# Attention scores from paired 64-row stacks in a one-layer vision tower

## The diff under test

Each of the two stacks now holds two heads: head 2j at partitions 0 to 55 and head 2j+1 at partitions 64 to 119, with two more rows each for the maximum. The depth falls from four parts to three (low times low is left out), and the zeros between are gone. The products for two heads stand next to each other in TensorE's queue, one with rows from partition 0, the other from partition 64, into two banks. The relative block is added in four products of 64 rows instead of two of 128. A unit of scores is now two heads and one block of keys instead of one head and two blocks. A group's load is 12 DMAs of 64 KB instead of 8 of 128 KB.

```diff
-SPLIT = 4 * D
+SIDE = P // 2
+GP = GH // 2
+SPLIT = 3 * D
 ALIBI = 2 * (NT - 1)
-MROW = P - 2
-Q_PARTS, K_PARTS = (0, 1, 0, 1), (0, 0, 1, 1)
+MROW = SPLIT + ALIBI
+DEPTH = MROW + 2
+Q_PARTS, K_PARTS = (0, 1, 0), (0, 0, 1)
...
-        q_stack = sb("q_stack", [P, NG, GH, T], F32R)
-        quarter = q_stack.rearrange("p g h t -> p g (h t)")
+        stacks = sb("stacks", [P, 2, NG, GP, T], F32R)
+        q_stack, k_stack = stacks[:, 0, :, :, :], stacks[:, 1, :, :, :]
...
        # load_stacks
-                    sp.dma_start(stack[i * D:(i + 1) * D, g, :, :].bitcast(F32),
-                                 src.rearrange("(h d) t -> d h t", d=D)).then_inc(stack_loaded[g].sem, 16)
+                    for side in range(2):
+                        at = side * SIDE + i * D
+                        sp.dma_start(stack[at:at + D, g, :, :].bitcast(F32),
+                                     src.rearrange("(h s d) t -> s d h t", s=2, d=D)[side]
+                                     ).then_inc(stack_loaded[g].sem, 16)
...
        # max_products
-            g, t, hd = n // 16, n % 16 // GH, n % GH
+            if n % 2:
+                return
+            g, t, pair = n // 16, n % 16 // GH, n % GH // 2
...
-            pe.wait_ge(s_done.sem, s_done.at(b, n - since))
-            pe.matmul(psS[k % 3][:, :], q_stack[0:MROW, g, hd, t * P:(t + 1) * P],
-                      k_stack[0:MROW, g, hd, :], start=True, stop=True).then_inc(s_full.sem, 1)
+            pe.wait_ge(s_done.sem, s_done.at(b, n + 1 - since))
+            for side in range(2):
+                deep = slice(side * SIDE, side * SIDE + MROW)
+                pe.matmul(psS[(k + side) % 3][:, :], q_stack[deep, g, pair, t * P:(t + 1) * P],
+                          k_stack[deep, g, pair, :], start=True, stop=True).then_inc(s_full.sem, 1)
...
-                    pool.memset(q_stack[SPLIT:P, :, :, :].bitcast(F32), 0.0).then_inc(cleared[0], 1)
-                    pool.wait_ge(cleared[0], 1)
-                    pool.memset(k_stack[SPLIT:P, :, :, :].bitcast(F32), 0.0).then_inc(cleared[1], 1)
...
        # TensorE, "scores"
-                            for i in range(2):
-                                s, out_bank = 2 * half + i, psP[(2 * k + i) % 3]
-
-                                pe.wait_ge(p_done.sem, p_done.at(b, 2 * n + i - since(2 * k + i)))
-                                pe.matmul(out_bank[:, s * P:(s + 1) * P], ident16[:, :], rel_block[:, :],
-                                          start=True, stop=True)
-                            for i in range(2):
-                                s, out_bank = 2 * half + i, psP[(2 * k + i) % 3]
-                                pe.matmul(out_bank[:, :], k_stack[:, g, hd, s * P:(s + 1) * P],
-                                          q_stack[:, g, hd, :], start=False, stop=True,
+                            banks = [psP[(2 * k + i) % 3] for i in range(2)]
+                            for turn in range(2):
+                                for side in range(2):
+                                    half = slice(side * SIDE, (side + 1) * SIDE)
+                                    if turn == 0:
+                                        pe.wait_ge(p_done.sem, p_done.at(b, 2 * n + side - since(2 * k + side)))
+                                    pe.matmul(banks[side][:, s * P:(s + 1) * P], ident_fold[half, turn, :],
+                                              rel_fold[half, turn, :], start=(turn == 0), stop=(turn == 1))
+                            for side in range(2):
+                                deep = slice(side * SIDE, side * SIDE + DEPTH)
+                                pe.matmul(banks[side][:, :], k_stack[deep, g, pair, s * P:(s + 1) * P],
+                                          q_stack[deep, g, pair, :], start=False, stop=True,
                                           skip_group_check=True).then_inc(p_full.sem, 1)
```

More of the change, by code:

```diff
@@ L218, in tower @@
         w2_raw = h_and_ln.rearrange("p i t c -> p (i t) c")
-        q_stack = sb("q_stack", [P, NG, GH, T], F32R)
-        quarter = q_stack.rearrange("p g h t -> p g (h t)")
+        stacks = sb("stacks", [P, 2, NG, GP, T], F32R)
+        q_stack, k_stack = stacks[:, 0, :, :, :], stacks[:, 1, :, :, :]
+        quarter = stacks.rearrange("p w g h t -> p (w g h t)").rearrange("p (q n) -> p q n", q=4)
         w1_first = [quarter[:, i, :].rearrange("p (c n) -> p c n", c=CH) for i in range(2)]
@@ L236, in tower @@
         ones = tk("ones", [P, P], BF16)
-        ident16 = tk("ident16", [P, P], BF16)
+        ident_fold = tk("ident_fold", [P, 2, P], BF16)
         rel = tk("rel", [P, 2 * T - P], F32)
-        rel_block = tk("rel_block", [P, P], BF16)
+        rel_fold = tk("rel_fold", [P, 2, P], BF16)
         numbers = tk("numbers", [P, E], F32)
@@ L243, in tower @@
         run = tk("run", [P, E], BF16)
-        k_stack = tk("k_stack", [P, NG, GH, T], F32R)
         residual = tk("residual", [P, NB * NT, C], F32)
@@ L247, in tower @@
         rows_placed = sem("rows_placed")
-        cleared = [sem("q_cleared"), sem("k_cleared")]
-        stack_loaded = [signal(f"stack_loaded{g}", 1, 16 * 8) for g in range(NG)]
+        stack_loaded = [signal(f"stack_loaded{g}", 1, 16 * 2 * 2 * len(Q_PARTS)) for g in range(NG)]
         s_full, s_done = signal("s_full", NA), signal("s_done", NA)
@@ L310, in tower @@
             before32 = em("before32", [P, P], F32)
-            rel_block32 = em("rel_block32", [P, P], F32)
+            rel_fold32 = em("rel_fold32", [P, 2, P], F32)
+            ident_fold32 = em("ident_fold32", [P, 2, P], F32)
             rows32 = em("rows32", [8, 2, T], F32)
@@ L383, in tower @@
                 (before32[:, :], earlier),
-                (rel_block32[:, :], relative_block),
+                *[(fold[side * SIDE:(side + 1) * SIDE, :, :], src.rearrange("(j k) n -> k j n", j=2))
+                  for fold, src in ((rel_fold32, relative_block), (ident_fold32, identity)) for side in range(2)],
                 (rel[:, :], relative),
@@ L413, in constant_rows @@
                         sp.wait_ge(later_loaded, 16 * len(later_loads))
[L414 to L422, removed]
+                        for which, stack in ((0, q_stack), (1, k_stack)):
+                            for side in range(2):
+                                at = side * SIDE + SPLIT
+                                sp.dma_start(stack[at:at + ALIBI + 2, :, :, :].rearrange("p g h t -> p (g h) t")
+                                             .bitcast(F32),
+                                             rows32[:, which, :].unsqueeze(1).to_broadcast([ALIBI + 2, H // 2, T])
+                                             ).then_inc(rows_placed, 16)
                     def body(b, steps):
@@ L462, in _ @@
                                    empty[:, :, 0:C]).then_inc(scattered, 16)
-                    pool.wait_ge(cleared[1], 1)
                     def low_qkv():
@@ L705, in _ @@
                     dve.tensor_copy(before[:, :], before32[:, :])
-                    dve.tensor_copy(ident16[:, :], ident[:, :])
-                    dve.tensor_copy(rel_block[:, :], rel_block32[:, :])
+                    dve.tensor_copy(ident_fold[:, :, :], ident_fold32[:, :, :])
+                    dve.tensor_copy(rel_fold[:, :, :], rel_fold32[:, :, :])
                     dve.wait_ge(turned, 2)
@@ L817, in body @@
                             for hd in range(GH):
-                                sp.dma_start(q_stack[MROW:MROW + 2, n, hd, :].bitcast(F32),
+                                at = hd % 2 * SIDE + MROW
+                                sp.dma_start(q_stack[at:at + 2, n, hd // 2, :].bitcast(F32),
                                              m_rows[hd:hd + 1, :, :].bitcast(F32)).then_inc(m_loaded.sem, 16)
@@ L849, in body @@
                         if what == "max":
-                            max_products(pe, b, n, k, since(k))
+                            max_products(pe, b, n, k, since(k + 1))
                         elif what == "rows":
@@ L859, in body @@
                         elif what == "scores":
-                            g, half, hd = n // 8, n % 8 // GH, n % GH
+                            g, s, pair = n // 8, 2 * (n % 8 // GH) + n % 2, n % GH // 2
                             if n % 8 == 0:
                                 pe.wait_ge(m_loaded.sem, m_loaded.at(b, g))
-                            for i in range(2):
-                                s, out_bank = 2 * half + i, psP[(2 * k + i) % 3]
-                                pe.wait_ge(p_done.sem, p_done.at(b, 2 * n + i - since(2 * k + i)))
-                                pe.matmul(out_bank[:, s * P:(s + 1) * P], ident16[:, :], rel_block[:, :],
-                                          start=True, stop=True)
-                            for i in range(2):
-                                s, out_bank = 2 * half + i, psP[(2 * k + i) % 3]
-                                pe.matmul(out_bank[:, :], k_stack[:, g, hd, s * P:(s + 1) * P],
```

(16 more changed lines are left out.)

## The computation

```python
h = einsum('bhid,oi,od->bho', x, weighted_sum, weight)      # 4 x 512 x 256
q, k, v = split(layernorm(h) @ W_qkv + b_qkv)               # 16 heads, D = 16
scores = einsum('bhtd,bhsd->bhts', q, k) / sqrt(D) + slopes[:, None, None] * minimum(s - t, 0)
h = h + (softmax(scores) @ v) @ W_proj + b_proj
# then top-2 routing to 8 experts, gelu(x @ W1 + b1) @ W2 + b2, weighted and added back
```

## The kernel as it stood

| what | value |
|---|---|
| time, median of 3 runs | 735.06 us (734.28 to 740.69) |
| span of the profiled execution | 742.4 us |
| PE busy | 605.5 us (82%) |
| DVE busy | 411.1 us (55%) |
| ACT busy | 317.1 us (43%) |
| attention alone | roughly 160 to 450 us of the span |
| 210 to 350 us: PE, DVE, ACT busy | 126.94, 89.17, 78.79 us of 140 |

### Profiler output for the unedited kernel

How to read it: one execution, slowest core, us unless ns; L and a number is a source line. 1 busy time by engine, 2 the same in 40 slices (tenths; PEclk the granted TensorE clock), 3 DMA queues, 4 the chain that set the end, 5 groups by cost and what they waited for, 6 DMA issues and landing times. The chain is left out here.

```text
span 742.4 us, 12283 instructions
## 1 busy us (share of the span) xinstructions
PE 605.5 (82%) x3613; PEld 433.0 (58%) x3613; DVE 411.1 (55%) x1042; ACT 317.1 (43%) x564; POOL 268.0 (36%) x216
## 2 busy tenths in 40 slices
PE   2889994779989987998979988606898898898892
PEld 2879984545445443454435532405787787787782
DVE  5535452577657575676646651212666666666642
ACT  2134341327656545555646556203335335334340
POOL 7334531321100222020500240540584584584533
PEclk9979998679999999899989989856999999999997
DMA  8746579540393045613273000132335535535122
GB/s 263 167 151 215 211 171 195 145 171 2 59 115 59 30 82 103 95 35 57 79 90 57 29 28 3 54 113 72 111 68 135 156 64 134 156 64 134 44 30 28
DMA packets 49711, 73.79 MB, mean 99 GB/s; under 512 B 6520, under 2 KB 31443, under 8 KB 49680
## 3 DMA queue, kind: packets, MB, share of 16 engines
q1 hardware_dynamic: 38640, 57.12, 33.2%
q0 software_dynamic: 6288, 7.77, 6.3%
q10 hardware_dynamic: 4752, 8.52, 3.3%
HBM read 50.09 MB, written 23.72 MB: 99 GB/s over the span
## 5 line engine op out<-in xcount | busy, mean ns | idle before, releaser
L281 DVE CUSTOM_DVE_ANT_0 masked<-bank,rel 128x512 bf16<-128x512 f32 x256 | 168.5, 688 | 86.8 <-PE bank L272 84.0
L964 ACT ACTIVATE probs<-bank 128x512 f32<-128x512 f32 x256 | 138.8, 594 | 108.6 <-PE bank L873 103.7
L272 PE MATMUL bank<-k_stack,q_stack 126*128 126x512 f32 x256 | 111.0, 467 | 21.3 <-DMA k_stack<-parts 13.4
L1364 DVE TENSOR_TENSOR hidden<-act_raw,hidden 128x512 fp32r<-128x512 f32 x64 | 84.0, 1323 | 79.7 <-ACT hidden L1333 79.7
L272 PEld LDWEIGHTS bank<-k_stack,q_stack 126*128 126x128 f32 x256 | 51.4, 202 | 77.6 <-DVE top_score L281 46.1
L873 PE MATMUL bank<-q_stack,k_stack 128*128 128x512 f32 x256 | 94.3, 450 | 0.0
L1325 ACT ACTIVATE act_raw<-bank,b1T 128x512 f32<-128x512 f32 x64 | 43.8, 688 | 112.7 <-DVE hidden L1364 86.1
L1413 POOL DMA_INDIRECT out_dram<-given,taken x32 | 57.0, 1782 | 89.3 <-DVE given L1377 82.0
L1146 POOL TENSOR_TENSOR m_rows<-m_raw,m_rows 4x512 fp32r<-4x512 f32 x16 | 20.4, 1272 | 146.5 <-ACT m_raw L956 146.5
L886 PE MATMUL bank<-probs,v_aug 128*32 128x512 f32 x512 | 72.5, 642 | 0.0
L1174 POOL DMA_INDIRECT slots<-rows,slot_at x32 | 31.8, 992 | 55.7 <-DVE slot_at L1055 47.2
(11 more groups left out here) (166 smaller groups left out, 1288.3 us busy)
## 6 DMA issues: line engine op xcount, KB each, us to landing
x_tiles_in<-in_x_dram SPq DMA_DIRECT2D x16, 512.0 KB, 4.4
parts<-qk_part ACTq DMA_DIRECT2D x32, 256.0 KB, 2.3
q_stack<-parts SPq DMA_DIRECT2D x64, 128.0 KB, 4.1
k_stack<-parts SPq DMA_DIRECT2D x64, 128.0 KB, 6.0
x_tiles_in<-in_L_ffn_W_dram SPq DMA_DIRECT2D x8, 1024.0 KB, 5.0
h_and_ln<-in_L_ffn_W_dram SPq DMA_DIRECT2D x8, 1024.0 KB, 7.5
slots<-empty SPq DMA_DIRECT2D x8, 520.0 KB, 6.1
taken<-slots SPq DMA_DIRECT2D x8, 520.0 KB, 3.8
```

The source lines that it names most:

```text
L272: pe.matmul(psS[k % 3][:, :], q_stack[0:MROW, g, hd, t * P:(t + 1) * P], k_stack[0:MROW, g, hd, :], start=True, stop=True).then_inc(s_full ...
L281: dve.tensor_tensor_reduce(masked[k % 3][:, :], psS[k % 3][:, :], rel[:, first:first + T], 1.0, LOWEST, ALU.add, ALU.max, top_score[g % 2] ...
L964: act.activation(probs[n // GH % 2][:, hd, i, :], psP[(2 * k + i) % 3][:, :], ACT.Exp, scale=slope[g * GH + hd]).then_inc(p_done.sem, 1)
L1364: dve.tensor_tensor(hidden[1][:, k, :], act_raw[k % 2][:, :], hidden[0][:, k, :], ALU.subtract).then_inc(h_low.sem, 1)
```

## Forecast, written ahead of the run

The prediction took TensorE to set the pace in the attention stage. From 735 us it took 32 saved by pairing and added 8 for the stack loads, about 711 us, with a range of 692 to 736 us.

## On the chip

New time over old: 0.971, so faster.

The changed kernel took 715.92 us (715.08 to 718.27, 4 runs), the kernel before, beside it, 737.88 us (734.28 to 742.45). The ratio is 0.971, 95% interval 0.965 to 0.976. The profiled execution of after has a span of 716.5 us, 25.9 us less than that of before. A run's time is about 1.8 us longer than its span; so the profiled execution of before is some 6 us longer than its median run, that of after some 2 us, and lengths of stages taken from the two profiles add up to 26 us where the medians differ by 22.

A forecast was written before the change was run, and what follows sets the result against it.

The forecast's parts named there:

- 32 us off the attention for pairing: Attention stage: two units take about 3.0 us instead of 3.51, 0.5 us times 64, 32 us saved.
- 8 us for the loads: Attention's stack loads: twelve issues of 64 KB instead of eight of 128 KB, less time to hide in; 8 us added.
- The halves overlap: Attention, TensorE: paired large products run together, eight costing like four, some 1.1 us less per two units; relative block unchanged.
- Two units in 3.0 us: Attention: TensorE needs about 2.4 us, VectorE 2.45 plus other work; with less look-ahead, about 3.0 us instead of 3.51.
- A term left at nothing: Attention: a lower granted TensorE clock, from a less full array, was named only as a risk; no us in the sum.
- strongest way to the other side: Attention: halves run one after the other, or TensorE's clock is granted lower; slower by over 1% had chance 0.14.
- The cleared rows at the start are off the path: Kernel start: the clearing of rows was claimed not to affect the time; no us in the sum.
- The other side: Attention without overlap: extra small products and lost look-ahead add 0.4 us per two units, 26 us; about 762 us, slower chance 0.14.

## Review

### Why the prediction was right in the sum and wrong in its parts

The total was forecast as 711 us and measured as 715.92, faster as forecast. The sum behind it was wrong. It took 32 us off the attention for pairing and added 8 us for the loads; measured is about the reverse, the loads carry the gain and the pairing hardly any. That the sum of 24 us saved came near the measured 22 is luck: its errors cancelled.

- **Main cause: the loads of the stacks.** With these loads alone (three parts, DMAs of 64 KB) and the products left as they were, the kernel took 722.69 us instead of 737.48, 14.8 of the 22 us of the whole change (ratio 0.978, 0.972 to 0.9845; the whole change 0.971, 0.965 to 0.976). The prediction gave the loads the wrong sign: it counted twelve issues against eight and a shorter time to hide in. TensorE's waits for stacks in the attention fell from 13.4 to 6.6 us, since a group is 0.75 MB instead of 1 (with three parts in the old 128 KB DMAs they fell to 6.3). And it did not look at the end of the embedding, where the first batch's four groups are loaded. SyncE issued the 32 DMAs of 128 KB in 15.5 us (103.37 to 118.91), 4.2 MB at 270 GB/s; the full DMA engines moved 131 to 148 GB/s most of that time, and ScalarE waited 13.2 us for its store of q and k. Halving the DMAs' size alone, at the same bytes, shortened this part by 10.6 us and the longest wait for a store to 4.9; the three parts alone, at the old size, did not shorten it. In every kernel run here this part took 39.5 to 43.6 us with DMAs of 64 KB and 52.0 to 55.7 us with DMAs of 128 KB. The changed kernel issues its 48 DMAs of 64 KB in 24.2 us, 130 GB/s, about what the engines moved, so that no long queue builds ahead of the stores; that this pacing is the mechanism is an inference from these rates. The Trainium skill, DMA: Bandwidth & Descriptors, section Bandwidth, advises to batch DMAs to 1 MiB or more and calls those under 64 KB dominated by their descriptors. For a transfer alone that may hold; here halving DMAs from 128 to 64 KB made the kernel 0.55% faster (0.25 to 0.85), as the longest wait for a store behind them fell from 13.2 to 4.9 us, though the attention became 4.8 us longer.

- **The halves overlap: right.** Two products of 512 columns end within 0.47 to 0.51 us, where two of 128 rows took 0.71: about 0.2 us less for each of the four pairs in two units, 0.9 us by this estimate, where the prediction had 1.1. Nor does the relative block cost more: its four products of 64 rows took 0.29 us, the two of 128 rows 0.28. The Trainium skill, TensorE: Matmul & The Clock Gate, Part 3, says that products in different row groups of the array run at the same time; the trace agrees, with 0.47 to 0.51 us for two against 0.71.

- **Two units in 3.0 us: mis-sized.** Two units of the schedule are four maxima, four score products and one block of value products. At the full clock they take 3.28 us, so the gain is 0.23 us of 3.51, not 0.5; over 64 such stretches of two units that would be 15 us, not 32. TensorE has 0.53 us of waiting in them, for VectorE to free banks: a pair takes two of three, as the prediction had seen, but it was priced too low. In a unit without values the way round, from one pair of maxima to the next, takes 1.43 us, set by the product, VectorE's maximum and the freed bank, not by TensorE's work. Letting each product wait for its own bank alone changed nothing (3.27 us); the second of the pair then holds up the queue.

- **A term left at nothing: TensorE's lower clock took the pairing's gain back.** The attention of the changed kernel took 301.3 us, that of the kernel before with only its loads changed 298.3. The mean granted clock over these stretches was 0.82 and 0.93. As the clock has two levels, 2.4 and 1.2 GHz, it stood at the lower one for about 2 x 0.18 x 301 = 108 us and 2 x 0.07 x 298 = 42 us. Cut at the same 62 starts of value products, the changed kernel is 9.5 us shorter in the 37 stretches that both ran wholly at the full clock, and 12.3 us longer in the other 25. At the lower level two units take 5.09 us instead of 3.28. The prediction had named a lower clock as its strongest way to the other side, and gave it no share in the likely case. The lower clock is no accident of one run: over whole executions it was 0.883 to 0.905 in all twelve with paired products and no filler, and 0.913 to 0.933 in all with unpaired ones. Its size does vary: the changed kernel with GpSimd's clearing put back has the same attention code, and had 0.88 and 296.7 us (7.3 us shorter in 44 stretches at the full clock, 5.4 us longer in the other 18). So in single executions the pairing is worth between 3 us lost and 2 gained there. Why the clock is lower is not shown. A TensorE with more gaps would fit: at the start of the attention it waits 0.94 of every 1.73 us for VectorE where the unpaired kernel waits for nothing, and the clock of the changed kernel rises some 12 us later there. But with two throwaway products put into TensorE's wait the clock was 0.90 and the four runs took 714 to 731 us, which does not settle it.

- **"The cleared rows at the start are off the path": wrong by some 2 us.** The 5th token tile came 5.5 us earlier. Putting GpSimd's clearing back cost 1.8 us of it in one execution, where kernels with the same start differ by 1 us: it delays the 512 KB that fill the output's spare rows from 9 to 19 us, onto the DMAs behind which the fifth token tile waits (TensorE: 6.2 us of waiting before, 2.9 after, 4.5 with the clearing back). About 3 us more are left to what else is new there, the constant rows (written to eight partitions at a time instead of six and two) and the loads of the relative block and the identity; neither was tried alone.

- **The other side did not come.** It was 762 us (735 + 26 is 761) for halves that run one after the other, or a lower clock. The first did not happen; the second did, and cost about what the pairing brought.

### What to carry to other kernels

Cut the span at events that both versions share before believing a sum: a total within the range can come from stages that nobody forecast. When a change also alters transfers, look at each place where they are issued in bulk, and at who else uses the DMA engines then; the size of a DMA there can be worth more than the arithmetic. Less work for TensorE is only a gain at the same granted clock, so price a saving there at both levels.

### What was not expected of the hardware

- Bulk loads of 2 KB runs to 16 partitions filled the DMA engines at 131 to 148 GB/s while the same engines moved 300 to 390 GB/s in other slices; moving them to other partitions did not help (ratio 0.999). Why the rate is so low is open.
- With the attention's code unchanged, its mean granted clock was 0.82 in one execution and 0.88 in another, and its length 301.3 and 296.7 us.
- The kernels with paired products ran at a lower mean granted clock in every execution, 0.883 to 0.905 over the whole kernel against 0.913 to 0.933. What lowers it is open.
